# Scaling on ScalarE with a one-operation residual, and routing temporaries in PSUM, in a fused Mamba-2 and mixture-of-experts kernel

### Which function is being tuned?

```python
def mamba2(u):                        # 8 heads of 64, state 64
    z, xBC, dt = split(u @ in_w.T)
    dt = softplus(dt + dt_bias)
    xBC = silu(causal_conv4(xBC) + conv_b)
    xh, B, C = split(xBC)
    state = exp(dt * A) * state + (dt * xh) B      # over 512 steps
    y = (state C + D * xh) * silu(z)
    y = y * rsqrt(mean(y * y) + eps) * rms_w
    return y @ out_w.T
h = x
for i in range(2):
    h = h + mamba2(layernorm(h) * ln_w[i] + ln_b[i])
x = layernorm(x + h)
logits = x @ gate_w + gate_b
weights, experts = top_k(logits, 2);  weights = softmax(weights)
for e in experts:                     # 2 of 8 for each token
    a, g = split(x @ w1[e] + b1[e])
    out += weights[e] * ((silu(g) * a) @ w2[e] + b2[e])
x = layernorm(x + out)
```

### Which lines change?

In the routed steps and in the last layer step, the scaling by the RMS factor becomes four ScalarE operations in place (`end_scale`), placed on ScalarE's list right behind the copy of the first state, and VectorE adds the residual in one 128x1024 operation (`end_add`). The plain steps and the epilogue keep `end_b`. The small temporaries of the routing (indices as floats, signs, weights, positions, slots) move to unused columns of PSUM bank `pe0`, beside `CBT`; the two one-hot tensors are no longer added by VectorE but accumulated by TensorE in two pairs of matmuls, and a few operations change order. Since `CBT` shares the bank, its product for the next step's first chunk now also waits for `slot_ready`.

```diff
--- before.py
+++ after.py
@@ -254,17 +254,16 @@
         dtr, nab, e1, l1 = carve(NK, NH), carve(NK, NH), carve(NK, NH), carve(NK, NH)
         dt_s, a_s = carve(2, NK, NH), carve(2, NK, NH)
         logit, top8 = carve(NK, NE), carve(NK, 8)
-        top_i, top_f = carve(NK, 8, dt=U32), carve(NK, 8)
-        gap, p2 = carve(NK), carve(NK)
-        oh1, oh2, oh = carve(NK, NE), carve(NK, NE), carve(NK, NE)
-        pos, pick, base = carve(NK, NE), carve(2, NK, NE), carve(NK, NE)
-        pw = carve(NK, 2)
+        top_i = carve(NK, 8, dt=U32)
+        gap = carve(NK)
+        oh = carve(2, NK, NE)
+        pick, base = carve(2, NK, NE), carve(NK, NE)
         slot = carve(2, 2 * NK, dt=U32)
         win_raw = carve(2, KD, DPROJ, peek=True)
         g = carve(2, NH, HD)
         ob = carve(2, NK, D)
         x1b = carve(2, NK, QW)
-        sgn, e_gt = carve(NK), carve(NK)
+        p2 = carve(NK)
 
 
         carve = carver()
@@ -308,6 +307,19 @@
         py = ctx.enter_context(nc.psum_tensor("py", [P, T], F32))
         pz = ctx.enter_context(nc.psum_tensor("pz", [P, T], F32))
         CBT, IDENT4 = pe_[0][:, 0:P], pe_[1]
+
+        def scratch(first, *shape):
+
+            n = 1
+            for s in shape:
+                n *= s
+            ap = pe_[0][:, P + first:P + first + n]
+            return ap.rearrange("p (a b) -> p a b", a=shape[0]) if len(shape) == 2 else ap
+
+        TOP_F, BEST = scratch(0, NK, 2), scratch(8, NK)
+        E_GT, SIGN = scratch(12, NK), scratch(16, NK)
+        MORE, SLOT = scratch(20, NK), scratch(24, NK, 2)
+        POS = scratch(32, NK, NE)
         CS, STEP, BTR = pm[:, 0:3 * NK * NH], pm[0:NK * NH, P:2 * P], pm[:, 0:NK * DS]
         OUT = pm[:, T - D:T]
 
@@ -351,6 +363,7 @@
         ss_ready = sem("ss_ready")
         sve_ready, srs_ready = sem("sve_ready"), sem("srs_ready")
         ln_pow, r_pow = sem("ln_pow"), sem("r_pow")
+        h_scaled = sem("h_scaled")
         h_ready = sem("h_ready")
         stored = [sem("stored0"), sem("stored1")]
         hx_ready = sem("hx_ready")
@@ -635,9 +648,11 @@
                     pe.wait_ge(oh_ready, st.u - NB)
 
                     def go(bank):
-                        pe.matmul(bank[:, 0:NK * NE], tri_lt[:, :], oh.rearrange("p k e -> p (k e)"), start=True, stop=True)
-                        return pe.matmul(bank[:, NK * NE:2 * NK * NE], ones[:, :], oh.rearrange("p k e -> p (k e)"),
-                                         start=True, stop=True)
+                        for w, at in ((tri_lt, 0), (ones, NK * NE)):
+                            for s in range(2):
+                                ins = pe.matmul(bank[:, at:at + NK * NE], w[:, :], oh[:, s].rearrange("p k e -> p (k e)"),
+                                                start=(s == 0), stop=(s == 1))
+                        return ins
                 fill(st, name, go)
 
             def do_fills(st, names):
@@ -665,6 +680,8 @@
                 if k == 0:
                     pe.wait_ge(xc_done, 5 * c.u + 1)
                 at_least(pe, m_done, n)
+                if c.st.s3 and k == 0:
+                    pe.wait_ge(slot_ready, c.st.u - NB)
                 pe.matmul(CBT, bT[0:DS, q, tk], cT[0:DS, q, tk], start=True, stop=True).then_inc(cb_full, 1)
 
             def steps(v, vq):
@@ -1115,6 +1132,15 @@
                 e.wait_ge(out_full, c.n + 1)
                 e.activation(ob[:, c.q, c.k, :], OUT, ACT.Copy, scale=1.0 / S2).then_inc(out_free, 1)
 
+            def end_scale(st):
+                wq = 1 - st.q
+                e.wait_ge(srs_ready, st.u)
+                e.wait_ge(out_free, NK * st.u)
+                e.sem_inc(hop, 1)
+                for k in range(NK):
+                    ins = e.activation(ob[:, wq, k, :], ob[:, wq, k, :], ACT.Copy, scale=srs[:, k:k + 1])
+                ins.then_inc(h_scaled, 1)
+
             def x1_out(st, d):
                 bank, _ = wait_fill(st, f"t{d}")
                 e.activation(x1T[:, d, :], pa[bank][:, :], ACT.Copy).then_inc(a_free[bank], 1)
@@ -1268,6 +1294,7 @@
                 chunk_a(c[1])
                 conv_first(st, "c4")
                 first_state(c[0])
+                end_scale(st)
                 conv_first(st, "c0")
                 squares(c[0])
                 chunk_c(c[0])
@@ -1495,6 +1523,13 @@
                                                    hres[:, wq, k, :], ALU.mult, ALU.add)
                 ins.then_inc(h_ready, 1)
 
+            def end_add(st):
+
+                wq = 1 - st.q
+                dve.wait_ge(h_scaled, st.u - NB)
+                dve.wait_ge(hres_in[wq], 16 * ((st.h + 1) if wq == 0 else st.h))
+                dve.tensor_tensor(ob[:, wq], ob[:, wq], hres[:, wq], ALU.add).then_inc(h_ready, 1)
+
             def weigh(st):
 
                 v, vq = st.u + 1, 1 - st.q
@@ -1547,7 +1582,7 @@
                                   ALU.add).then_inc(z_free, 1)
 
             def s3_stats(st):
-                ch = Chain(dve, c_dve3, 14, st.u - (NB + 1))
+                ch = Chain(dve, c_dve3, 12, st.u - (NB + 1))
                 wq = 1 - st.q
                 dve.wait_ge(h_ready, st.u)
                 for k in range(NK):
@@ -1576,16 +1611,18 @@
                 for k in range(NK):
                     ins = dve.max_index(top_i[:, k, :], top8[:, k, :], logit[:, k, :])
                 ch.link(ins)
-                dve.tensor_tensor(gap, top8[:, :, 1], top8[:, :, 0], ALU.subtract).then_inc(gap_ready, 1)
-                ch.link(dve.tensor_copy(top_f, top_i))
+                dve.tensor_copy(BEST, top8[:, :, 0])
+                ch.link(dve.tensor_copy(TOP_F, top_i[:, :, 0:2]))
+                dve.tensor_tensor(gap, top8[:, :, 1], BEST, ALU.subtract).then_inc(gap_ready, 1)
                 iota = iota_e[:, :].unsqueeze(1).to_broadcast([P, NK, NE])
-                dve.tensor_tensor(oh1, iota, top_f[:, :, 0].unsqueeze(2).to_broadcast([P, NK, NE]), ALU.is_equal)
-                ch.link(dve.tensor_tensor(oh2, iota, top_f[:, :, 1].unsqueeze(2).to_broadcast([P, NK, NE]), ALU.is_equal))
-                dve.tensor_tensor(oh, oh1, oh2, ALU.add).then_inc(oh_ready, 1)
+                for s in range(2):
+                    ins = dve.tensor_tensor(oh[:, s], iota, TOP_F[:, :, s].unsqueeze(2).to_broadcast([P, NK, NE]),
+                                            ALU.is_equal)
+                ins.then_inc(oh_ready, 1)
                 wq = 1 - st.q
-                dve.tensor_tensor(x1b[:, wq, :, E_MIN], top_f[:, :, 0], top_f[:, :, 1], ALU.min)
-                ch.link(dve.tensor_tensor(e_gt, top_f[:, :, 0], top_f[:, :, 1], ALU.is_gt))
-                ch.link(dve.tensor_scalar(sgn, e_gt, 2.0 / (S1 * S2), -1.0 / (S1 * S2), ALU.mult, ALU.add))
+                dve.tensor_tensor(x1b[:, wq, :, E_MIN], TOP_F[:, :, 0], top_i[:, :, 1], ALU.min)
+                ch.link(dve.tensor_tensor(E_GT, TOP_F[:, :, 0], top_i[:, :, 1], ALU.is_gt))
+                ch.link(dve.tensor_scalar(SIGN, E_GT, 2.0 / (S1 * S2), -1.0 / (S1 * S2), ALU.mult, ALU.add))
 
             def s3_place(st, ch):
 
@@ -1594,26 +1631,29 @@
                 rank = pa[bank][:, 0:NK * NE].rearrange("p (k e) -> p k e", k=NK)
                 total = pa[bank][:, NK * NE:2 * NK * NE].rearrange("p (k e) -> p k e", k=NK)
                 dve.wait_ge(p2_ready, st.u - NB)
-                prev = count
-                for k in range(NK):
-                    ins = dve.tensor_tensor(base[:, k, :], prev[:, :] if k == 0 else base[:, k - 1, :], total[:, k, :], ALU.add)
-                    ch.link(ins)
-
-                dve.tensor_tensor(pos[:, 0, :], rank[:, 0, :], count[:, :], ALU.add)
-                dve.tensor_tensor(pos[:, 1:NK, :], rank[:, 1:NK, :], base[:, 0:NK - 1, :], ALU.add).then_inc(a_free[bank], 1)
+                dve.tensor_tensor(MORE, p2, SIGN, ALU.mult)
+                for k in range(NK - 1):
+                    ch.link(dve.tensor_tensor(base[:, k, :], count[:, :] if k == 0 else base[:, k - 1, :], total[:, k, :],
+                                              ALU.add))
+
+                dve.tensor_tensor(POS[:, 0, :], rank[:, 0, :], count[:, :], ALU.add)
+                dve.tensor_tensor(POS[:, 1:NK, :], rank[:, 1:NK, :], base[:, 0:NK - 1, :], ALU.add)
+                dve.tensor_tensor(base[:, NK - 1, :], base[:, NK - 2, :], total[:, NK - 1, :], ALU.add).then_inc(a_free[bank], 1)
+                dve.tensor_copy(x1b[:, wq, :, W_MORE], MORE)
                 dve.wait_ge(a_free[bank], before + 1)
                 dve.tensor_copy(count[:, :], base[:, NK - 1, :])
-                dve.tensor_tensor(pick[:, 0], pos, oh1, ALU.mult)
-                dve.tensor_tensor(x1b[:, wq, :, W_MORE], p2, sgn, ALU.mult)
-                ch.link(dve.tensor_tensor(pick[:, 1], pos, oh2, ALU.mult))
-                dve.tensor_scalar(x1b[:, wq, :, W_OTHER], x1b[:, wq, :, W_MORE], -0.5, 0.5 / (S1 * S2), ALU.mult, ALU.add)
-                dve.tensor_reduce(pw[:, :, 0], pick[:, 0], AX.X, ALU.add)
```

(14 more changed lines are left out.)

### What does the profiler show before the change?

One profiled execution on the slowest core, in us unless ns is written; L12 is line 12 of the kernel. 1 busy time (PEld: TensorE's weight loads), 2 busy tenths in 40 slices (PEclk: granted clock), 3 DMA queues, 4 the chain that ended last, 5 costly groups with the idle time before them and its releaser, 6 DMA issues. The chain is left out here.

```text
span 1506.0 us, 39969 instructions
## 1 busy us (share of the span) xinstructions
PE 1306.1 (87%) x13076; PEld 1027.2 (68%) x13077; DVE 1141.8 (76%) x2512; ACT 782.5 (52%) x1786; POOL 804.1 (53%) x740
## 2 busy tenths in 40 slices
PE   3789999999998888988973399999999999999970
PEld 1456665656565555655653389999999999999970
DVE  4889999999998999999986566656566565565547
ACT  4666766666665545555532144445444444444434
POOL 2466776676666657666676163424063333061782
PEclk9999999999998989889986699999999999999995
DMA  6203434333342313303331422303022313101494
GB/s 181 96 29 113 127 126 126 117 98 95 98 126 95 131 43 110 116 29 108 103 113 64 145 86 91 119 28 119 28 76 71 115 32 112 35 28 45 130 211 157
DMA packets 94652, 145.68 MB, mean 97 GB/s; under 512 B 13488, under 2 KB 77488, under 8 KB 94448
## 3 DMA queue, kind: packets, MB, share of 16 engines
q1 hardware_dynamic: 79216, 97.06, 20.3%
q0 software_dynamic: 15072, 46.51, 10.5%
q10 hardware_dynamic: 288, 1.19, 0.2%
HBM read 103.06 MB, written 41.67 MB: 96 GB/s over the span
## 5 line engine op out<-in xcount | busy, mean ns | idle before, releaser
L981 PE MATMUL pe<-arena 128*128 128x128 f16 x3408 | 217.9, 219 | 17.1 <-issue 17.0
L981 PE MATMUL pa<-arena 128*128 128x128 f16 x3408 | 215.5, 218 | 2.9 <-issue 2.9
L981 PEld LDWEIGHTS pe<-arena 128*128 128x128 f16 x3408 | 201.0, 97 | 24.0 <-issue 22.2
L1376 ACT ACTIVATE arena<-pe,arena 128x128 f32<-128x128 f32 x568 | 162.2, 372 | 80.9 <-PE pe L981 80.5
L981 PEld LDWEIGHTS pa<-arena 128*128 128x128 f16 x3408 | 198.1, 97 | 3.0 <-issue 3.0
L993 PE MATMUL py<-arena 128*128 x1704 | 197.8, 273 | 2.0 <-DVE arena L1968 1.1
L1480 DVE SCALAR_TENSOR_TENSOR arena<-pa,arena 128x511 f32<-128x511 f32 (+2 forms) x240 | 178.5, 745 | 8.0 <-ACT arena L1056 2.1
L1940 DVE SCALAR_TENSOR_TENSOR pm<-pa,arena 128x128 f32<-128x128 f32 x284 | 80.5, 352 | 134.6 <-ACT arena L1376 123.1
L993 PEld LDWEIGHTS py<-arena 128*128 128x128 f16 x1704 | 163.3, 98 | 20.7 <-issue 2.9
L2093 POOL TENSOR_SCALAR arena<-arena 128x1536 f16<-128x1536 f32 (+2 forms) x35 | 42.7, 1221 | 205.8 <-DVE arena L1968 200.8
L703 PEld LDWEIGHTS py<-arena 128*128 128x128 f32 x1024 | 129.4, 204 | 33.7 <-issue 21.6
(11 more groups left out here) (224 smaller groups left out, 2570.6 us busy)
## 6 DMA issues: line engine op xcount, KB each, us to landing
arena<-step_rows SPq DMA_DIRECT2D x64, 512.0 KB, 6.4
arena<-in_w_exp POOLq DMA_DIRECT2D x32, 768.0 KB, 4.7
arena<-queue SPq DMA_DIRECT2D x74, 129.5 KB, 2.1
answer<-arena SPq DMA_DIRECT2D x71, 128.0 KB
arena<-in_x SPq DMA_DIRECT2D x16, 512.0 KB, 6.9
answer<-zeros SPq DMA_DIRECT2D x10, 512.0 KB, 4.8
arena<-h SPq DMA_DIRECT2D x9, 512.0 KB, 6.1
h<-arena SPq DMA_DIRECT2D x8, 512.0 KB, 3.0
```

The source lines that it names most:

```text
L981: ins = pe.matmul(bank[:, f * P:(f + 1) * P], w_split[:, p, hl, d * 2 * FF + col:d * 2 * FF + col + P], x[:, r, d, :], start=(n == 0), sto ...
L1376: ins = e.activation(sg[:, half, f, :], GATE[half][:, f * P:(f + 1) * P], ACT.Silu, bias=b1a[:, bass.ds(ex_, 1), ff], scale=1.0 / S1)
```

### How fast was the old version?

| | |
|---|---|
| median of 3 runs | 1512.39 us (1509.54 to 1521.79) |
| profiled execution | 1507.78 us, span 1506.0 us |
| TensorE matmul busy | 1306.1 us (87%), mean granted clock 0.943 |
| VectorE busy | 1141.8 us (76%) |
| ScalarE busy | 782.5 us (52%) |
| GpSimd busy | 804.1 us (53%) |

### What was predicted before the run?

VectorE was taken to set the pace in the routed steps; 6 us for each of five full steps, 4 for the first, 4 for the last layer step and 3 for the epilogue: 41 off 1512.4, so 1472 us, between 1450 and 1494.

### Faster or slower?

Change in run time: -2.8%.

| | before | after |
|---|---|---|
| median | 1514.77 us (1509.54 to 1521.79, 4 runs) | 1474.57 us (1472.57 to 1475.94, 4 runs) |
| span of the profiled execution | 1506.0 us | 1470.7 us |
| VectorE busy | 1141.8 us | 1087.3 us |
| TensorE, mean granted clock | 0.943 | 0.948 |

The ratio is 0.972, with a 95% interval of 0.9692 to 0.9749: 2.8% faster. (The median of before is that of all runs of this comparison.

A forecast was written before the change was run, and what follows sets the result against it.

The forecast's parts named there:

- That VectorE sets the pace, with waits hidden in its busy time: In the eight token-routing steps VectorE runs back to back, waiting 2 to 4 us per some 55 us step; much busy time isn't work.
- 6 for five of them and 4 for the first: Net gain forecast for the six full routed steps: 6 us for each of five, 4 us for the first.
- The routing, a saving of 4.3 us a step: Routing operations with an operand in PSUM lose about 1.7, 0.75, 0.75, 0.65 and 0.9 us, less 0.4 for added copies.
- The residual, 5.14 to 1.22 us, "3.9 us" of saving: In a full step, four 128x256 residual operations on VectorE become one 128x1024 addition, removing 3.9 us.
- The prediction's discount: Not all 8.2 us per full step kept: TensorE and the gating chain are close behind, so 6 us counted in five steps.
- The last layer step, 4 us: Gain forecast for the last layer step, one of the eight steps that route tokens: 4 us.
- The epilogue, 3 us: Gain forecast for the epilogue, which also routes tokens: 3 us.
- That ScalarE's 2.1 us fit into its wait: ScalarE's scaling costs about 2.1 us and fits into the 2.63 us it waited for the convolution's matmuls.
- The way to "slower", the product held behind the slots: Scaling delays addition and convolution, product behind slots holds TensorE at step ends: some 3 us net loss seven times, about 1533 us; slower by over 1%: 0.04.

### Why was the prediction right in its sum and wrong in some of its terms?

**The main cause.** Routing temporaries that VectorE reads or writes in SBUF wait there for GpSimd; in PSUM they don't. With every operation and its order kept and only those 64 columns put back into SBUF, the changed kernel took 1515.28 us, as long as the kernel before (ratio 0.9995, 0.9975 to 1.0015), against 1474.57 us. With the routing in PSUM and the old residual the kernel took 1485.12 us (0.9781): 2.2 of the 2.8% need nothing else. The run with the columns in SBUF lost 40 us, more than the 32 us that the routing brought alone: it keeps the new residual, and in it TensorE waits 8.2 us for the late slots, a wait that the kernel before doesn't have. What of the 40 us goes through that wait wasn't separated. In a routed step operations on 4 to 32 elements a partition took 0.5 to 2.0 us. In one such step five of them ended at 582.06, 585.87, 586.88, 587.91 and 588.98 us, and GpSimd's operations at 582.03, 585.84, 586.86, 587.89 and 588.89. In the epilogue, with GpSimd idle, the same operations took 0.16 to 0.24 us. The Trainium skill, "SBUF — State Buffer", section "Who interferes with whom", states that VectorE and GpSimd share a pair of SBUF ports, which a VectorE operation takes for its whole length: one with two SBUF inputs, against a GpSimd operation that reads SBUF, or a copy, cast or tensor-scalar in its two-port mode. The trace agrees as far as it goes: operations of those kinds could take 0.5 to 2.0 us beside GpSimd, while the reductions, and neighbours with one operand in PSUM, keep their 0.17 to 0.7 us; which mode an operation ran in, it doesn't show.

**That VectorE sets the pace, with waits hidden in its busy time: right of the kernel before, not of the changed one.** It was 94% busy through the routed steps (312.3 of 333.6 us), and 6.0 us were gained per full step; the prediction had counted 6 for five of them and 4 for the first. In the changed kernel VectorE is busy for 261.0 of the 297.4 us of these steps and TensorE's matmuls for 278.7, so TensorE is the busier of the two.

**The routing, a saving of 4.3 us a step: right, somewhat low.** From the first small operation behind the index search to the last, without the two large ones and the waits in between, it went from 8.6 to 3.3 us, which is 5.3 us.

**The residual, 5.14 to 1.22 us, "3.9 us" of saving: right on VectorE, wrong as a saving.** This is the step that failed. The prediction let the two parts give back a little each, half a microsecond here and there. With the scaling and the single addition alone (the end change) the kernel took 1514.79 us, ratio 0.999 (0.9959 to 1.002): seven times 3.9 us brought nothing that can be measured. On top of the routing it brought about 10 us (1485.12 to 1474.57). The saving turned into waits: between the first and the last residual VectorE's busy time fell by 20 us and the stretch stayed as long as before (328.5 and 328.2 us); for TensorE's state product alone VectorE waited 13.7 us instead of 0.9. TensorE was at half clock there. In one step sixteen small products took 3.68 instead of 2.00 us, with a mean granted clock of 0.51 over 10 us, and VectorE, now early, waited 3.6 us for one result. The slow stretch is not new, the kernel before has it in five of six steps; but there VectorE came late enough to wait little. Six useless products ahead of TensorE's wait for GpSimd's gating product, and nothing else, brought the clock to full there in five of six steps and took the kernel from 0.999 to 0.9884 of the kernel before (1499.88 us).

So what TensorE did at half clock held that kernel back by some 16 us. How much of the lost 27 us that is, isn't shown, as the six products weren't tried in the kernel before: there twelve products at the step's end brought 8 us (0.9944), and against that the end change with its six products is worth some 9 us by the ratios, whose intervals overlap; on top of the routing it brought about 10. A further part was the addition itself, beside which GpSimd's gating product takes some 2.1 instead of 1.3 to 1.5 us: moved away from it, the kernel took 1506.71 us (0.9935). How the loss divides stays open.

**Why the sum held all the same: two errors cancelled, in part by luck.** In a full step the two parts took 5.3 and 3.9 us off VectorE, 9.2 us where the prediction had 8.2, and 3.2 us of it went, where the prediction had taken off 2.2. Taken alone the routing kept all of its gain: 32 us (1517.09 to 1485.12), which is what 5.3 us in six steps come to. The prediction's discount was for both parts alike, and it was the residual that paid. The two parts aren't independent either: on top of the end change the routing brought 40 us, alone 32. It shortened TensorE's wait for VectorE at the end of each step from 24.0 to 7.3 us over the routed steps (4.5 with both parts), and the time at half clock went from 68 to 44 us (38 with both); what these two are worth in time wasn't separated. Nor is the sum as close as it looks: between the two profiled executions 35.3 us were gained, between the medians 40.2, and 41 were forecast (from 1512.4 us that gives 1471.4, which the prediction has as 1472).

**The last layer step, 4 us: wrong.** From its residual to that of the epilogue it took 36.0 us before and 35.8 after. VectorE's busy time fell from 27.6 to 24.9 us, but TensorE's mean granted clock fell from 0.86 to 0.76 and its matmuls were busy for 30.6 us instead of 26.7. Its small routing operations weren't slow before either: the gap, the slowest, took 0.58 us.

**The epilogue, 3 us: wrong.** Nothing was gained there. GpSimd isn't at work beside those operations, so they took 0.16 to 0.24 us before as well, as the trace of the kernel before shows.

**That ScalarE's 2.1 us fit into its wait: right.** They took 1.7 us, and VectorE's addition waited for them only once, 2.4 us in the last layer step, where they stand behind another copy. The scaling by itself gained nothing either: with it on ScalarE and four additions of 256 columns instead of one of 1024, the four took 5.08 us and the kernel 1490.4 us.

**The way to "slower", the product held behind the slots: didn't come about.** TensorE shows no wait at that product in the changed kernel; with the temporaries in SBUF, where the slots are late, it waited 8.2 us there over the routed steps.

### What carries over to other kernels?

Look for VectorE operations that take far longer than the same form elsewhere in the trace, and lay them beside GpSimd's timeline: such waits are counted as busy, and one PSUM operand, or one long operation in place of four, takes them away. Do not add up savings on the pacing engine when TensorE stands close behind it: look at the granted clock in the stretch where the engine will arrive earlier. Here VectorE's wait at such a stretch grew from 0.9 to 13.7 us, half of a saving of 27. Take each part alone before saying which of them made the gain.

### What did the runs show of the hardware that I had not expected?

TensorE's clock could fall to half behind a wait of less than a microsecond, and stay at full behind a longer one. In the kernel before it was at 1.00 from 546 to 551 us, with a wait of 0.63 us for the gating product in it, and at a mean of 0.57 over the 8 us behind. In the changed kernel it stayed at 1.00 in two steps in which the same wait was 1.13 and 1.18 us. In the kernel with the end change alone it fell behind a wait of 1.36 us; with 1.6 us of small matmuls in front of the wait, 0.38 us of it was left and the clock was 1.00 in the same part of a step. Windows of the two kernels, from 3 us behind the start of the residual, the one with the end change alone first (busy time and count of TensorE, its weight loads, VectorE, ScalarE, GpSimd, then clock, DMA share and GB/s):

```profile
552.00:562.00 10.00, 10.00 (x36) 6.22 (x36) 6.58 (x16) 3.42 (x6) 5.00 (x5) 0.51 0.42 120
```

```profile
545.30:555.30 10.00, 10.00 (x59) 6.05 (x58) 9.08 (x21) 6.74 (x14) 7.03 (x7) 1.00 0.38 122
```

TensorE is busy for all of both windows, with 36 matmuls in the one and 59 in the other; the busy share alone would not have told them apart. With 2.9 us of filling at the end of the step, where the wait was 3.8 us, the slow stretch behind the residual went in four more of the six steps of the kernel before, for others at the steps' ends, and stayed in the kernel with the end change. What exactly decides the moment of the fall stays open, as does whether the six products would help the changed kernel, whose steps still hold 38 us at half clock, or the kernel before; that wasn't tried.
